# First attention: q and v projected from whole fp32 weights, k and g from split halves

## The diff under test

Half 0 of the eight attention slices is no longer split. ScalarE and VectorE leave out its high and low part; `hs` is kept once more as fp32 (`hs_f`, written by ScalarE from PSUM, and `hs_hi` and `hs_lo` are then made from it); `quarter` with kind 0 (q) and `project` with kind 0 (v) multiply the raw weights by `hs_f` in fp32, one product instead of three. They wait only for the slice's DMA. k and g keep three fp32r products. The five feed-forward slices are split as before, but ScalarE makes half 0 of slice 6+i behind `square` of step i (i from 2 to 6), and VectorE takes its low part behind `slot_sum` and no longer ahead of `slot_max`. `SPLITS` lists the order of ScalarE's high parts. The feed-forward waits for the new count of low parts. The diff without the renaming of local names:

```diff
@@ -53,6 +53,16 @@
 SLICES = len(ORDER)
+ATT_SLICES = 2 * NQ
+MLP_FROM = ATT_SLICES - 2
+SPLITS = [(n, 1) for n in range(LEAD)]
+for _i in range(STEPS):
+    SPLITS.append((LEAD + _i, 1))
+    if ATT_SLICES <= MLP_FROM + _i < SLICES:
+        SPLITS.append((MLP_FROM + _i, 0))
+SPLITS.append((SLICES - 1, 1))
@@ -173,6 +183,7 @@
     s.hs_hi, s.hs_lo = sb("hs_hi", [P, KD, TOK], F32R), sb("hs_lo", [P, KD, TOK], F32R)
+    s.hs_f = sb("hs_f", [P, KD, TOK])
     s.turned = sb("turned", [P, 2, 2, 2, 2, TOK])
...
@@ -240,7 +251,7 @@
     ints_set = sem("ints_set")
-    act_set, SET = sem("act_set"), dict(s1_first=1, hs_first=2, s2_first=4, u_high=5, m01_in=6)
+    act_set, SET = sem("act_set"), dict(s1_first=1, hs_whole=2, hs_first=3, s2_first=5, u_high=6, m01_in=7)
     w_first, w_low_a, w_low_b = sem("w_first"), sem("w_low_a"), sem("w_low_b")
@@ -304,7 +315,7 @@
                 return
-            pool.wait_ge(w_first, 2 * n + 2)
+            pool.wait_ge(w_first, SPLITS.index((n, 1)) + 1)
             pool.tensor_tensor(low_part(n, 1), raw(n, 1), high(n, 1).bitcast(F32), ALU.subtract).then_inc(w_low_b, 1)
@@ -377,8 +388,10 @@
-            if kind == 0 or n == FAST:
-                pe.wait_ge(w_low_a, n + 1 + (n > FAST) + kind)
+            if kind == 0:
+                pe.wait_ge(w_in[n % RING], 16 * (n // RING + 1))
+            elif n == FAST:
+                pe.wait_ge(w_low_a, 1)
             else:
@@ -387,7 +400,8 @@
             slot = slot_of("qk", q)
-            terms = [(c, w, h) for c in range(KD) for w, h in ((w_hi, hs_hi), (w_hi, hs_lo), (w_lo, hs_hi))]
+            pairs = ((w_hi, hs_hi), (w_hi, hs_lo), (w_lo, hs_hi)) if kind else ((w_raw, hs_f),)
+            terms = [(c, w, h) for c in range(KD) for w, h in pairs]
             for p in range(2):
@@ -399,7 +413,8 @@
             slot = slot_of("vg", q)
-            terms = [(c, h, w) for c in range(KD) for h, w in ((hs_hi, w_hi), (hs_lo, w_hi), (hs_hi, w_lo))]
+            pairs = ((hs_hi, w_hi), (hs_lo, w_hi), (hs_hi, w_lo)) if kind else ((hs_f, w_raw),)
+            terms = [(c, h, w) for c in range(KD) for h, w in pairs]
             for n, (c, h, w) in enumerate(terms):
@@ -525,11 +540,12 @@
         warm(pe, m, OO, WARM_HS)
-        pe.wait_ge(hs_second, 1)
+        pe.wait_ge(act_set, SET["hs_whole"])
         for j in range(2):
             quarter(j, 0, x1_mm)
             quarter(j, 1, x2_mm)
             if j == 0:
+                pe.wait_ge(hs_second, 1)
                 low_rank()
@@ -597,10 +613,6 @@
-        def split(n):
-            w_high(n, 0)
-            w_high(n, 1)
-
         def v_out(i):
@@ -648,26 +660,25 @@
         act.dma_start(m.pack[:, :], a["pack"]).then_inc(pack_in, 16)
-        w_high(0, 0)
         act.wait_ge(pack_in, 16)
         act.activation(s.s1_hi[:, :, :], ws1, ACT.Copy).then_inc(act_set, 1)
         act.wait_ge(hsT_mm, 1)
-        act.activation(hs_hi[:, :, :].rearrange("p c (g r) -> p g c r", g=G),
+        act.activation(hs_f[:, :, :].rearrange("p c (g r) -> p g c r", g=G),
                        PJ[0][:, :].rearrange("p (g c r) -> p g c r", g=G, c=KD), ACT.Copy).then_inc(act_set, 1)
+        act.wait_ge(act_set, SET["hs_whole"])
+        act.activation(hs_hi[:, :, :], hs_f[:, :, :], ACT.Copy).then_inc(act_set, 1)
         w_high(0, 1)
         act.wait_ge(s2_in, 16)
         for h in range(2):
             act.activation(w_s2[:, h * QW:(h + 1) * QW], s2_raw[h], ACT.Copy).then_inc(act_set, 1)
-        w_high(1, 0)
         act.wait_ge(uT_mm, 1)
         act.activation(uT[:, :], AW[0:RW, 0:TOK], ACT.Identity, bias=m.const("ucol")[0:RW, :]).then_inc(act_set, 1)
         act.activation(s.m01_r[:, :], m.const("m01"), ACT.Copy).then_inc(act_set, 1)
         w_high(1, 1)
-        w_high(2, 0)
         s_e(0)
         s_high(0)
         w_high(2, 1)
-        split(3)
+        w_high(3, 1)
         act.wait_ge(ints_set, INTS_SET["gn_set"])
@@ -678,8 +689,10 @@
             if now:
-                split(LEAD + i)
+                w_high(LEAD + i, 1)
                 square(i)
+                if ATT_SLICES <= MLP_FROM + i < SLICES:
+                    w_high(MLP_FROM + i, 0)
             if one:
@@ -690,7 +703,7 @@
                 g_t(i + 1)
-        split(SLICES - 1)
+        w_high(SLICES - 1, 1)
         ogT_out(LAST)
@@ -715,17 +728,13 @@
         def w_low(n, half=0):
-            dve.wait_ge(w_first, 2 * n + half + 1)
+            dve.wait_ge(w_first, SPLITS.index((n, half)) + 1)
             dve.tensor_tensor(low_part(n, half), raw(n, half), high(n, half).bitcast(F32), ALU.subtract).then_inc(w_low_a, 1)
-        w_low(0)
         dve.wait_ge(act_set, SET["s1_first"])
         dve.tensor_tensor(s.s1_lo[:, :, :], ws1, s.s1_hi[:, :, :].bitcast(F32), ALU.subtract).then_inc(s1_second, 1)
-        by = "p (g c r) -> p g c r"
         dve.wait_ge(act_set, SET["hs_first"])
-        dve.tensor_tensor(hs_lo[:, :, :].rearrange("p c (g r) -> p g c r", g=G), PJ[0][:, :].rearrange(by, g=G, c=KD),
-                          hs_hi[:, :, :].bitcast(F32).rearrange("p c (g r) -> p g c r", g=G),
-                          ALU.subtract).then_inc(hs_second, 1)
+        dve.tensor_tensor(hs_lo[:, :, :], hs_f[:, :, :], hs_hi[:, :, :].bitcast(F32), ALU.subtract).then_inc(hs_second, 1)
         low = slice(2 * RQ, RW)
@@ -833,11 +842,8 @@
             if j == 0:
-                w_low(1)
                 u_low()
                 clip(0)
-            if j == 1:
-                w_low(FAST)
         w_low(FAST, 1)
@@ -851,7 +857,6 @@
                 mask_scores(i + 1)
-            w_low(LEAD + i)
             if one:
@@ -861,6 +866,8 @@
                 slot_sum(i + 1)
+            if ATT_SLICES <= MLP_FROM + i < SLICES:
+                w_low(MLP_FROM + i)
             if LAST - 4 < i < LAST:
@@ -873,7 +880,6 @@
         y_out(LAST - 1)
-        w_low(SLICES - 1)
         y_out(LAST)
@@ -1063,7 +1069,7 @@
         q.then_inc(xT_tr, 1)
-        for done, slices in zip(l0.w_low, (SLICES + 1, SLICES - 1)):
+        for done, slices in zip(l0.w_low, (SLICES - ATT_SLICES + 1, SLICES - 1)):
             pe.wait_ge(done, slices)
```

More of the change, by code:

```diff
@@ L197, in attention0 @@
     xres, ident, w_raw, w_hi, w_lo = m.xres, m.ident, m.w_raw, m.w_hi, m.w_lo
-    hs_hi, hs_lo, turned, uT, w_s2 = s.hs_hi, s.hs_lo, s.turned, s.uT, s.w_s2
+    hs_hi, hs_lo, hs_f, turned, uT, w_s2 = s.hs_hi, s.hs_lo, s.hs_f, s.turned, s.uT, s.w_s2
     v_s, gs, es, es_hi, es_lo, enz, ok, ex = s.v_s, s.gs, s.es, s.es_hi, s.es_lo, s.enz, s.ok, s.ex
```

## The computation

```python
hs = einsum('bct,bcd->bdt', x, weights[conditions])   # per batch entry
q = rope(hs @ Wq.T); k = rope(hs @ Wk.T)              # 16 heads x 128, fp32
v = hs @ Wv.T
s = clip(hs @ Ws1.T @ Ws2.T + bs2, -32, 32)           # 64 slots a head
z = cumlogsumexp(s, axis=time); es = exp(s); enz = exp(-z)
A = where(causal, q @ k.T * DK**-0.5, 0)
ok = enz * (A @ es); qv = softmax(ok)
W2 = where(causal, (qv * enz) @ es.T, 0)
o = W2 @ v
g = hs @ Wg.T
x = x + (rmsnorm(o) * g_norm_weight * silu(g)) @ Wo.T
```

## Where the time went without the edit

| | before |
|---|---|
| time, median of 3 runs | 245.28 us (244.85 to 252.61) |
| the profiled execution's own time | 246.37 us |
| its span, slowest core (core 0) | 244.6 us (cores 237.1 to 244.6) |
| TensorE matmul busy | 204.0 us (83%) |
| VectorE busy | 172.1 us (70%) |
| ScalarE busy | 101.1 us (41%) |
| GpSimd busy | 106.9 us (44%) |
| mean granted TensorE clock, core 0 | 0.944 |
| low parts on VectorE (L719) | 14, 26.9 us, mean 1919 ns |
| low parts on GpSimd (L308) | 12, 30.9 us, mean 2575 ns |
| high parts on ScalarE (L598) | 26, 26.3 us, mean 1050 ns |

### Profiler output for the unedited kernel

The page is one execution under the profiler, slowest core; times in us unless marked ns, Lnnn a source line. Parts: engine busy times, 40 slices in busy tenths (PEclk is TensorE's granted clock), DMA queues, the critical chain, the costliest instruction groups (busy, mean ns, idle before and its releaser), DMA issues.

```text
span 244.6 us, 5338 instructions; the slowest of 8 cores (237.1 to 244.6 us)
## 1 busy us (share of the span) xinstructions
PE 204.0 (83%) x2183; PEld 162.8 (67%) x2188; DVE 172.1 (70%) x286; ACT 101.1 (41%) x199; POOL 106.9 (44%) x104
## 2 busy tenths in 40 slices
PE   7668879888697978959798589799978699779894
PEld 2468657677685857838576359699867577666652
DVE  0509998997779898896977855598767228682393
ACT  2335613625445253545476312322149222423462
POOL 4033893967564555762727720287306430000000
PEclk9797999999799999988999999979999899959999
DMA  6599995992041301350000009398100000000001
GB/s 176 128 272 314 351 335 167 314 322 79 3 172 24 151 3 24 150 181 0 3 0 3 0 14 262 102 344 283 42 0 4 0 0 0 5 3 5 0 0 43
DMA packets 6327, 26.15 MB, mean 107 GB/s; under 512 B 752, under 2 KB 2752, under 8 KB 4512
## 3 DMA queue, kind: packets, MB, share of 16 engines
q1 hardware_dynamic: 5312, 23.32, 29.9%
q0 software_dynamic: 704, 2.13, 2.6%
q10 hardware_dynamic: 288, 0.37, 0.7%
HBM read 25.55 MB, written 0.26 MB: 106 GB/s over the span
## 4 chain that ended last, share of the span: by engine, by line
PE 37%; issue 14%; DVE 13%; ACT 9%; POOL 7%; DMA 5%; SPq 0%; POOLq 0%; ACTq 0%; DVEq 0%
PE banks L996 6%; PE banks L394 6%; DMA w1r<-in_w1i 5%; PE banks L494 3%; ACT w_hi L598 3%; PE banks L441 2%; PE banks L108 2%; ACT ex L632 2%; POOL w_lo L308 2%; POOL rstd L333 2%; PE banks L1356 2%; PE banks L1393 1%; POOL og L338 1%; DVE og L795 1%; PE banks L1675 1%
## 5 line engine op out<-in xcount | busy, mean ns | idle before, releaser
L308 POOL TENSOR_TENSOR w_lo<-w_lo_raw,w_hi 128x1024 fp32r<-128x1024 f32 x12 | 30.9, 2575 | 9.9 <-ACT w_hi L598 9.9
L598 ACT ACTIVATE w_hi<-w_lo_raw 128x1024 fp32r<-128x1024 f32 x26 | 26.3, 1050 | 11.3 <-DMA w_lo_raw<-in_w_slices 11.2
L719 DVE TENSOR_TENSOR w_lo<-w_lo_raw,w_hi 128x1024 fp32r<-128x1024 f32 x14 | 26.9, 1919 | 2.7 <-ACT w_hi L598 2.7
L394 PE MATMUL banks<-hs_hi,w_hi 128*128 128x256 f32 x64 | 20.2, 316 | 9.0 <-ACT v_s L590 6.8
L108 PE MATMUL banks<-zeros 128*128 128x512 bf16 x73 | 20.7, 428 | 1.6 <-POOL zeros L293 1.3
L394 PEld LDWEIGHTS banks<-hs_hi,w_hi 128*128 128x128 f32 x64 | 13.5, 210 | 11.5 <-ACT v_s L590 9.0
L394 PE MATMUL banks<-hs_hi,w_lo 128*128 128x256 f32 x64 | 19.4, 303 | 0.0
L394 PE MATMUL banks<-hs_lo,w_hi 128*128 128x256 f32 x64 | 19.3, 302 | 0.0
L318 POOL TENSOR_TENSOR turned<-turn_x1c,turn_x2s 128x512 f32<-128x512 f32 x7 | 11.0, 1569 | 17.3 <-DVE turn_x2s L737 17.3
L979 POOL DMA_INDIRECT we_own<-in_we,expert_rows x8 | 10.6, 1325 | 17.7 <-DMA w1r<-in_w1i 15.5
L494 PE MATMUL banks<-wo,ogT_s 128*128 128x256 f32 x64 | 17.2, 399 | 0.0
(11 more groups left out here) (262 smaller groups left out, 596.8 us busy)
## 6 DMA issues: line engine op xcount, KB each, us to landing
w_lo_raw<-in_w_slices SPq DMA_DIRECT2D x12, 1024.0 KB, 10.3
tern_raw<-in_w SPq DMA_DIRECT2D x3, 768.0 KB, 9.9
wo<-in_wo SPq DMA_DIRECT2D x1, 2048.0 KB, 26.1
wo<-in_att_w SPq DMA_DIRECT2D x1, 1536.0 KB
w1r<-in_w1i SPq DMA_DIRECT2D x1, 1408.0 KB, 12.4
w_lo_raw<-in_w_slices SPq DMA_DIRECT2D x2, 512.0 KB, 6.6
w2r<-in_w2i SPq DMA_DIRECT2D x1, 704.0 KB, 7.0
wo<-in_att_b SPq DMA_DIRECT2D x1, 512.0 KB
```

Of the source, the lines that this page charges most:

```text
L308: pool.tensor_tensor(low_part(n, 1), raw(n, 1), high(n, 1).bitcast(F32), ALU.subtract).then_inc(w_low_b, 1)
L394: x = pe.matmul(banks_of(j)[half][:, p * TOK:(p + 1) * TOK], w[:, slot, at:at + P], h[:, c, :], start=(n == 0), stop=(n == len(terms) - 1))
L598: act.activation(high(n, half), raw(n, half), ACT.Copy).then_inc(w_first, 1)
L719: dve.tensor_tensor(low_part(n, half), raw(n, half), high(n, half).bitcast(F32), ALU.subtract).then_inc(w_low_a, 1)
```

## Measured

Change in run time: -3.9%.

The ratio of the changed kernel's time to the kernel before is 0.961, with an interval of 0.952 to 0.970: it is faster by about 4%. The times compared are 234.42, 234.42 and 236.28 us for the changed kernel and 243.54, 244.85 and 245.28 us for the one before: on average 235.0 against 244.6 us, 9.5 us less.

The account below looks back on a forecast made before the run. The weight split's chain was taken to bound the first attention's loop, and TensorE after the change, with steps of 14.0 us falling to about 12.6. Savings of 13.5 us less 3.5 us gave 235 us, range 229 to 243.

Parts of the forecast that it names:

- The chain: First attention's loop: without half 0's split the slot maximum starts some 2.7 us earlier, then TensorE sets the step.
- Prologue and first step: Ahead of the loop and in its first step, VectorE's three low parts of about 1.2 us go: 3 us saved.
- The steps without a half-0 split: Three loop steps left without any half-0 split: 1.4 us saved each, 4 us in all.
- steps 2 to 4: A feed-forward low part stays on VectorE ahead of the silu, no longer against GpSimd's: about 1 us each, 3 us.
- Steps 5 and 6: Late steps of the first attention's loop: 1.2 us saved each, 2.4 us in all.
- The last step: End of the first attention's loop: one ScalarE high part saved, 1.06 us.
- The allowance of 3.5 us: Taken off the summed gain for new waits behind moved low parts and a lower granted clock under denser fp32 work.
- The fp32 products: TensorE's q and v: about 0.3 us more for each, averaged over steps; at 256 columns 0.43 us, as three fp32r.

Follow-up runs that it names:

- q and v at fp32r prices: Changed kernel with three fp32r products (from the k or g half's high part, wrong results) in place of each fp32 product of q and v; 0.956 of the kernel before.
- the move alone: Kernel before with only the feed-forward slices' half 0 split two steps earlier, its low part behind the slot sum; q and v unchanged; 244.65 and 247.51 us.

## Looking back

### Why the prediction was right in time and direction, and which terms were off

The main cause of the outcome: in the kernel before, VectorE made the low parts of q and v in front of the slot maximum, on which the exponentials, the copy of v and TensorE's next projection hang. In the three steps in which it started right behind GpSimd's low part of k or g it waited that one out (2.66, 2.91 and 3.30 us for 1.22 us of work on core 0), while TensorE ran dry for about 2 us. With the fp32 products in and these splits still made, the kernel took 246.2 to 248.7 us; with only VectorE's low parts of q and v left out of that kernel it took 234.8 us; with those of the loop put behind the slot sum instead, 237.6 to 240.3 us.

Below, step i is the interval from the start of VectorE's weight mask (`wm`) number i to that of the next, the last one (step 7) up to the last `xres` addition of the first attention, each on the cores whose clock did not fall in it. The forecast was 235 us with a range of 229 to 243, the measured times are 234.4 to 236.3 us. Point by point:

- **The chain.** It said that the slot maximum could start about 2.7 us earlier and that TensorE would set the step. Shown: from the score mask to the slot maximum it is 1.31 us in place of 3.98 in the step that it was read from, 2.7 us less (2.0 to 2.3 in three others, 1.1 in step 0, 0.6 in steps 5 and 6). From 65 to 73 us the chain of the changed kernel is TensorE alone, and the 2 us wait for the copy of v is gone. It also counted ScalarE's high part as a piece of what the change saves there. That was wrong: with ScalarE still making the eight unused high parts every interval stayed within 0.02 us.
- **Prologue and first step, 3 us forecast.** The first weight mask comes 2.3 us earlier on average. Cores of one execution differ by 3 us in it, but the profiled kernels bear the size out: with the three low parts ahead of the loop the means are 41.6 to 42.2 us, without them 39.2 to 40.3.
- **The steps without a half-0 split, 1.4 us each, and steps 2 to 4, 1 us each: 7 us forecast.** Steps 0 to 4 became shorter by 0.25, 1.95, 1.39, 1.98 and 0.97 us, 6.5 us. The first is small since VectorE's low part took only 2.07 us there and since the fp32 products cost most there: with q and v at fp32r prices it was 0.82 us shorter. The 0.97 us of step 4 come from the feed-forward's low part, which the change moved out of the same place: the move alone gave the same 0.97. The step lengths came out at 11.2 to 12.5 us, against about 12.6 forecast.
- **Steps 5 and 6, 1.2 us each.** This term had the wrong sign: these intervals became longer by 0.42 and 0.45 us. The step that failed was to take the low part's length as what its old place costs, and its new place as free. At the old place it cost the slot maximum only 0.6 us in these steps (1.91 us from the score mask against 1.31), as VectorE had to wait for the slot scores anyway. At the new place it holds up GpSimd: in step 5 `es_lo` (1.68 instead of 0.73 us), in step 6 `rstd` (2.07 instead of 1.01 us). The chain of step 5 runs through `es_lo`, `rstd` and `og` to TensorE, which waits 1.3 us for `es_lo` where it waited 0.7. Set against each other, 0.95 and 1.06 us lost and 0.6 us won each time give 0.35 and 0.46 us, near what was measured. With the move alone, in a kernel that otherwise was the one before, the same two intervals grew by 0.41 and 0.47 us and the time did not change. The chain of the changed kernel in step 5, then TensorE's waits for `es_lo` in steps 4 and 5 (us in total, times, longest), changed and before:

```profile
106.58 1.68 POOL es_lo L335
108.26 0.96 POOL rstd L344
...
109.31 1.05 POOL og L349
110.36 0.14 issue
110.49 0.63 PE banks L456 x4
```

```profile
PE banks L451 <- POOL es_lo L335: 2.6, 2, 1.3
```

```profile
PE banks L436 <- POOL es_lo L324: 1.3, 2, 0.7
```

VectorE is full at the new place too, and goes straight on from the low part, though none of it is on the chain of this step:

```profile
106.46 1.22 DVE L732 TENSOR_TENSOR w_lo<-w_lo_raw,w_hi 128x1024 fp32r<-128x1024 f32 x1
107.60 1.74 DVE L838 TENSOR_REDUCE tern_sums<-tern_raw 128x1 f32<-128x1536 f32 x1
109.26 0.68 DVE L773 SCALAR_TENSOR_TENSOR gs<-gs,banks 128x512 f32<-128x512 f32 x1
```

- **The last step, 1.06 us.** Measured 0.69 us, and the move alone gave the same 0.69.
- **The allowance of 3.5 us for new waits and a lower clock.** The waits were real and are in the terms above. The clock went the other way: in the loop the cores had 12 stretches at half clock before and 2 after, worth 1.5 us a core on average, and on the slowest core before two such stretches lay in the loop. On core 0 of the kernel before the clock fell to 0.50 right after 2 us in which TensorE was idle, and that wait is gone. The Trainium skill, TensorE: Matmul & The Clock Gate, section "What's actually happening", says that the throttled clock is the resting state and activity releases it; the trace agrees, as the fall followed idling, and the changed kernel, which has no such gap up to step 3, had no fall there. That the denser work is the reason for all ten is not shown.
- **The fp32 products.** The rise was sized rightly: 3.11 us for v and g against 2.80, 1.73 us for a half of q against 1.44, 4.8 us in all. But one reading on the way was wrong: it took three fp32r products of 256 columns at 0.43 us, no less than the fp32 one, from twelve in 1.70 us just behind a wait, and by that q would have cost nothing more. The next twelve in the same chain take 1.44 us, 0.36 for three. Only 1.4 us of the 4.8 reaches the loop's time, in steps 0 to 2.

That the total fits so well is in part luck: steps 5 and 6 were 3.3 us too high (2.4 forecast, 0.9 lost), the start, steps up to 4 and the last step 1.6 us too high together, and against that stood the 3.5 us taken off for a lower clock where the clock gave 1.5 us, and 0.9 us behind the attention. The sum by what was measured, for the mean core: 2.3 (start) + 6.4 (intervals) + 1.5 (clock) + 0.9 (behind the attention) = 11.1 us, against 11.0 measured between the mean spans of the two profiled executions; between the times of the slowest core the gain is 9.5 us. Where the 0.9 us behind the attention come from stays open.

### What to carry to other kernels

An operation that prepares data for much later should not stand in an engine's list between a short wait and the operation that the other engines need next, least of all right behind a twin of it on the engine that it contends with: ask what runs beside it at that time, since here its company set its length at 3.30 or 1.22 us, and at the same place in the list it delayed the slot maximum by 2.7 us behind the twin and by 0.6 us without it. To move it helps only if the engine has room at the new place and nobody critical runs beside it there; to take it out, at the price of slower products on an engine that was waiting, gained, together with the move, 9.5 us. Read a gain from what the engines do in each step, as a wait removed in one place was partly given back by the next limit.

### What the hardware showed that was not expected

Two elementwise operations with both inputs in SBUF, one on VectorE and one on GpSimd, did not share bandwidth but took turns, and the one that came second paid. VectorE's low part behind GpSimd's took 3.30 us and ended 1.09 us after it; in front of `es_lo` it kept its 1.22 us, and `es_lo` took 1.68 us for 0.74. In step 0 of the kernel before it went round twice on core 0: VectorE's low part started at 44.52 behind a GpSimd operation that ended at 45.51 and took 2.07 us, and GpSimd's low part, started at 45.47 behind VectorE's, took 3.38 us for 2.39. The Trainium skill, SBUF — State Buffer, section "Who interferes with whom", calls the shared pair of ports an exclusive lock and says that a VectorE instruction with two SBUF inputs contends with a GpSimd instruction that reads SBUF; these durations agree.

The granted clock fell on core 0 of the kernel before 0.3 us after an idle gap of TensorE of 2.0 us (61.2 to 63.2 us), while TensorE was already busy again, and this fall cost 1.46 us of a step, of which the next step gave back 0.29. Such gaps of 1.5 to 2.1 us came four times on each of the eight cores and the clock fell 12 times in the loop, so most of them passed without a fall.
